# Two-layer decoder with cross-attention: a new order of the stages within a round

**Trace summary.** The page is one execution under the profiler, slowest core; times in us unless marked ns, Lnnn a source line. Parts: engine busy times, 40 slices in busy tenths (PEclk is TensorE's granted clock), DMA queues, the critical chain, the costliest instruction groups (busy, mean ns, idle before and its releaser), DMA issues.

```text
span 498.6 us, 16397 instructions
## 1 busy us (share of the span) xinstructions
PE 475.3 (95%) x7061; PEld 406.9 (82%) x7067; DVE 365.3 (73%) x820; ACT 321.6 (65%) x591; POOL 4.2 (1%) x15
## 2 busy tenths in 40 slices
PE   7999999999989999999999999899999999896897
PEld 7999999999878888878888888788888788684575
DVE  5576887887658755567966579966969975798973
ACT  4677787877566666677566566666667556445644
POOL 1000000000000000000000000000000000000000
PEclk9999999999999999999999999999999999988999
DMA  6376452200501211111111111111111100000000
GB/s 201 108 254 203 168 166 84 64 23 28 206 1 45 79 50 44 44 44 44 44 44 44 44 44 44 44 44 44 42 44 44 44 3 3 3 1 0 1 11 28
DMA packets 12236, 30.86 MB, mean 62 GB/s; under 512 B 1666, under 2 KB 4867, under 8 KB 11396
## 3 DMA queue, kind: packets, MB, share of 16 engines
q1 hardware_dynamic: 11716, 29.08, 18.2%
q0 software_dynamic: 192, 0.51, 0.3%
q10 hardware_dynamic: 256, 0.23, 0.1%
HBM read 29.35 MB, written 0.46 MB: 60 GB/s over the span
## 4 chain that ended last, share of the span: by engine, by line
PE 69%; DVE 20%; ACT 5%; issue 4%; DMA 1%; DVEq 0%; ACTq 0%
PE psb L1461 10%; PE psb L1451 9%; PE psa L1370 8%; PE psa L1522 8%; PE psb L1540 6%; PE psa L1383 4%; PE pst L1392 4%; PE psb L1423 3%; PE psa L1403 2%; ACT shared L628 2%; DVE shared L998 1%; DVE st L782 1%; PE pst L1607 1%; DVE scratch L972 1%; PE psb L1414 1%
## 5 line engine op out<-in xcount | busy, mean ns | idle before, releaser
L1461 PE MATMUL psb<-wkv,cx 128*125 128x256 f32 x576 | 80.3, 288 | 2.7 <-DVE kx L1004 2.7
L1451 PE MATMUL psb<-cx,wkv 128*128 128x500 f32 x276 | 74.5, 405 | 0.8 <-ACT vmem L471 0.8
L1461 PEld LDWEIGHTS psb<-wkv,cx 128*125 128x125 f32 x576 | 71.0, 186 | 4.9 <-DVE kx L1004 3.0
L471 ACT ACTIVATE vmem<-psb 125x512 f32<-125x512 f32 x45 | 26.8, 596 | 50.1 <-PE psb L1461 49.8
L1451 PEld LDWEIGHTS psb<-cx,wkv 128*128 128x128 f32 x276 | 48.3, 188 | 12.6 <-ACT vmem L471 1.1
L1522 PE MATMUL psa<-qb,kx 32*125 32x112 f32 x1536 | 54.7, 279 | 0.8 <-ACT shared L628 0.6
L998 DVE TENSOR_SCALAR shared<-shared,top 125x896 f32<-125x896 f32 x48 | 30.8, 683 | 32.8 <-ACT shared L628 32.6
L1522 PEld LDWEIGHTS psa<-qb,kx 32*125 32x125 f32 x1536 | 46.3, 183 | 8.3 <-issue 3.5
L628 ACT ACTIVATE shared<-psa 125x1792 f32<-125x1792 f32 x24 | 40.0, 1668 | 17.4 <-PE psa L1522 17.2
L1370 PE MATMUL psa<-cx 128*128 128x448 f32 x192 | 44.5, 382 | 0.7 <-ACT cx L362 0.7
L628 ACT ACTIVATE smem<-psa 125x1792 f32<-125x1792 f32 x23 | 38.3, 1667 | 9.4 <-PE psa L1522 9.4
(11 more groups left out here) (350 smaller groups left out, 833.7 us busy)
## 6 DMA issues: line engine op xcount, KB each, us to landing
ring<-ctx_t_dram SPq DMA_DIRECT2D x24, 500.0 KB, 3.4
whd<-wqk_dram SPq DMA_DIRECT2D x16, 256.0 KB, 2.7
qb<-wvp_dram SPq DMA_DIRECT2D x8, 256.0 KB, 2.8
whd<-wo_dram SPq DMA_DIRECT2D x16, 128.0 KB, 2.6
wraw<-w_dram SPq DMA_DIRECT2D x2, 1024.0 KB, 5.8
mats_sb<-mats_dram SPq DMA_DIRECT2D x1, 1536.0 KB, 8.1
wraw<-gate_dram SPq DMA_DIRECT2D x1, 1024.0 KB, 6.8
wraw<-up_dram SPq DMA_DIRECT2D x1, 1024.0 KB, 6.5
```

The lines of the kernel that those rows point to most:

```text
L471: nc.scalar.activation(vu[u % 2][:, 2 * r:2 * r + 2, :, 0:XD], bank[0:CT, :].rearrange("p (t h d) -> p t h d", t=2, d=XD), ACT.Copy).then_ ...
L1451: last = nc.tensor.matmul(bank[:, 0:UT], wkv[a][:, 0, c, m * P:(m + 1) * P], cx[b][u % 2][:, c, :], start=(a == b and c == 0), stop=(a == ...
L1461: last = nc.tensor.matmul(bank[0:CT, t * D:(t + 1) * D], cx[b][u % 2][:, c, a0:a0 + CT], wkv[a][:, 1, c, :], start=(a == b and c == 0), st ...
```

**Timings so far.**

| | before |
|---|---|
| median of 3 runs | 501.18 us (501.16 to 501.75) |
| profiled execution: span from first to last instruction | 498.6 us |
| PE busy | 475.3 us (95%) |
| PE weight loads busy | 406.9 us (82%) |
| DVE busy | 365.3 us (73%) |
| ACT busy | 321.6 us (65%) |
| mean granted TensorE clock, share of full speed | 0.992 |
| chain that ended last: PE, DVE, ACT | 69%, 20%, 5% |

**Computes.**

```python
k = proj(at, Wk, bk, T); v = proj(at, Wv, bv, T)      # at: context, (8, 1500, 256)
scores = einsum('bhsd,bhtd->bhst', q, k) / 4           # clipped, masked
probs = softmax(scores)
ctx = einsum('bhst,bhtd->bhsd', probs, v)
delta = layernorm(residual_scale * (ctx @ Wo.T + bo))
x = x + delta
# then, token by token: quantised gated FFN with a Hadamard transform,
# and the second layer: attention, context summary, FFN
```

**Modification.** The loop's order on TensorE becomes: scores, keys, early steps, values, late steps, weighted values of the round before. Values are projected into `A0`, the first bank of the scores, no longer into the keys' bank. So that this bank is read out early, the exponential is split: first bank, then the other three; its semaphore `s_ex` counts two a round. The next scores wait until the values have left `A0`. Moving keys is always ScalarE's work now; the three rounds with a silu still give the values' move to VectorE, and their rounding goes back to ScalarE, after the values' move as in all rounds. `take_raw` moves to the start of the round after. Most tail steps up to the sixth are called one round (or one place) later; steps from the seventh on keep their places.

```diff
-SILU = (16, 28, 40)
-BEHIND = (17, 29, 41)
+SILU = (17, 29, 41)
@@ scalar
 first:  -o == 2: root(2, t)                  +o == 3
 early:  -o == 1: move_ctxT(t)                +o == 2
         -o == 3: move_gB(t); move_xqT(t)     +o == 4
 late:   -o == 2: root(3, t)                  +o == 3
         -o == 4: back()                      +o == 5
             def exponential(s):
                 act.wait_ge(s_qk, s + 1)
                 if s >= 2:
                     act.wait_ge(s_pv, s - 1)
-                nc.scalar.activation(ex[s % 2], psa[0:CT, :, 0:448], ACT.Exp, scale=0.25).then_inc(s_ex, 1)
+                nc.scalar.activation(ex[s % 2][:, 0:1, :], psa[0:CT, 0:1, 0:448], ACT.Exp, scale=0.25).then_inc(s_ex, 1)
+                nc.scalar.activation(ex[s % 2][:, 1:4, :], psa[0:CT, 1:4, 0:448], ACT.Exp, scale=0.25).then_inc(s_ex, 1)
 
                 exponential(s)
-                if s >= 2 and s not in BEHIND and u + 1 < B * UPB:
+                if s >= 2 and u + 1 < B * UPB:
                     move_k(u + 1, r, kvb)
...
-                if r == 0 and s not in SILU and u + 2 < B * UPB:
-                    round_up(u + 2)
...
                 if s not in SILU and u + 1 < B * UPB:
-                    move_vu(u + 1, r, kvb)
+                    move_vu(u + 1, r, A0)
+                if r == 0 and u + 2 < B * UPB:
+                    round_up(u + 2)
@@ vector
 early:  -o == 2: centre_delta(t)             +o == 3
         -o == 4: scale_gate(t)               +o == 5
         -o == 6: butterfly 1 and 2           +o == 6: times_up(t); butterfly 0
 between: -o == 2: add_delta(t)               +o == 3
 late:   -o == 2: quantise(t)                 +o == 3
         -o == 5: times_up(t); butterfly 0    +o == 6: butterfly 1 and 2
             for s in range(PAIRS - 2):
+                if s % 6 == 1 and s > 1:
+                    take_raw(s // 6 - 1)
                 if s % 2 and s // 2 + 2 < B * UPB:
                     remainder(s // 2 + 2)
-                if s in BEHIND:
-                    take_k(s // 2 + 1, 1)
...
                 clip(s)
+                if s in SILU:
+                    take_vu(s // 2 + 1, s % 2)
...
                 weigh(s // 2, s % 2)
-                if s in SILU:
-                    take_vu(s // 2 + 1, s % 2)
-                    round_here(s // 2 + 2)
-                if s % 6 == 0 and s:
-                    take_raw(s // 6 - 1)
@@ tensor
 scores:
                 if pp:
-                    pe.wait_ge(s_ex, pp)
+                    pe.wait_ge(s_ex, 2 * pp)
+                    pe.wait_ge(s_vue, min(pp + 2, PAIRS))
 early:  -o == 1: turn_divided(t)             +o == 1: turn_context(t); o == 2: turn_divided(t)
         -o == 3: spread_scale, turn_xq       +o == 4
 late:   -o == 0: turn_context(t)
         -o == 1: project_o(t)                +o == 2
         -o == 3, 4: gate_up(t, 0), (t, 1)    +o == 4, 5
                 scores(s)
                 if s >= 2 and u + 1 < B * UPB:
-                    pe.wait_ge(s_vue, s + 2)
+                    pe.wait_ge(s_ke, s + 2)
                     project_k(u + 1, r, kvb)
-                if s:
-                    weighted_values(s - 1)
...
                 if u + 1 < B * UPB:
-                    pe.wait_ge(s_ke, max(s + 3, 4))
-                    if s == 1:
-                        pe.wait_ge(s_vue, 3)
-                    project_vu(u + 1, r, kvb)
+                    pe.wait_ge(s_ex, 2 * s + 1)
+                    project_vu(u + 1, r, A0)
...
                 for t in reversed(range(NT)):
                     late(t, s - 12 * (t + 1))
+                if s:
+                    weighted_values(s - 1)
```

More of the change, by code:

```diff
@@ L582, in first @@
             def first(t, o):
-                if o == 2:
+                if o == 3:
                     root(2, t)
@@ L590, in early @@
             def early(t, o):
-                if o == 1:
+                if o == 2:
                     move_ctxT(t)
-                if o == 3:
+                if o == 4:
                     move_gB(t)
@@ L605, in late @@
             def late(t, o):
-                if o == 2:
+                if o == 3:
                     root(3, t)
-                if o == 4:
+                if o == 5:
                     back()
@@ L819, in move_v @@
                 nc.vector.tensor_copy(v0[j % 2][:, 2 * g:2 * g + 2, :], A2[0:TT, :].rearrange("p (t d) -> p t d", t=2)).then_inc(s_ve, 1)
[L821 to L827, removed]
             def remainder(u):
@@ L991, in clip @@
             def clip(pp):
-                dve.wait_ge(s_ex, pp + 1)
+                if pp < PAIRS - 1:
+                    dve.wait_ge(s_ex, 2 * pp + 2)
                 for t in range(2):
                     if pp == PAIRS - 1:
-                        dve.wait_ge(s_ex, pp + 1 + t)
+                        dve.wait_ge(s_ex, 2 * pp + 1 + t)
                     key = TPU * (pp // 2 % UPB) + 2 * (pp % 2) + t
@@ L998, in clip @@
                     nc.vector.tensor_scalar(half, half, top[:, pp // 2 // UPB, key:key + 1], 1.0 / ECLIP, ALU.min, ALU.max).then_inc(s_clip, 1)
[L1001 to L1004, removed]
             def take_vu(u, r):
@@ L1008, in take_vu @@
                 dve.wait_ge(s_pv, 2 * (u - 2) + r + 1)
-                nc.vector.tensor_copy(vu[u % 2][:, 2 * r:2 * r + 2, :, 0:XD], kvb[0:CT, :].rearrange("p (t h d) -> p t h d", t=2, d=XD)).then_inc(s_vue, 1)
+                nc.vector.tensor_copy(vu[u % 2][:, 2 * r:2 * r + 2, :, 0:XD], A0[0:CT, :].rearrange("p (t h d) -> p t h d", t=2, d=XD)).then_inc(s_vue, 1)
             def divide(t):
@@ L1181, in early @@
                     divide(t)
-                if o == 2:
+                if o == 3:
                     centre_delta(t)
-                if o == 4:
+                if o == 5:
                     scale_gate(t)
                 if o == 6:
-                    butterfly(t, 1)
-                    butterfly(t, 2)
+                    times_up(t)
+                    butterfly(t, 0)
                 if o == 10:
@@ L1208, in late @@
             def late(t, o):
-                if o == 2:
+                if o == 3:
                     quantise(t)
-                if o == 5:
-                    times_up(t)
-                    butterfly(t, 0)
+                if o == 6:
+                    butterfly(t, 1)
+                    butterfly(t, 2)
                 if o == 7:
@@ L1681, in hidden @@
                 if t == 0:
-                    pe.wait_ge(s_ex, PAIRS + 1)
+                    pe.wait_ge(s_ex, 2 * PAIRS)
                 elif t == 1:
@@ L1692, in early @@
                 if o == 1:
+                    turn_context(t)
+                if o == 2:
                     turn_divided(t)
-                if o == 3:
+                if o == 4:
                     spread_scale(t)
@@ L1710, in late @@
             def late(t, o):
-                if o == 0:
-                    turn_context(t)
-                if o == 1:
+                if o == 2:
                     project_o(t)
-                if o == 3:
+                if o == 4:
                     gate_up(t, 0)
-                if o == 4:
+                if o == 5:
                     gate_up(t, 1)
```

**After the run.** New time over old: 1.0045, so close to no change.

| | before | after |
|---|---|---|
| median (4 runs each) | 501.17 us (500.87 to 501.75) | 503.76 us (502.95 to 503.97) |
| ratio, 95% interval | | 1.0045 (1.0030 to 1.0059) |
| profiled execution: span | 498.6 us | 501.1 us |
| idle of the weight loads ahead of the weighted values, put to "issue" | 14.6 us in 42 waits | 1.7 us in 5 waits |

The account below looks back on a forecast made before the run. It took TensorE to set the pace of the 46 rounds. About 16 us gained less 12 us lost in tail steps gave net 4 us, so 497 us, with 489 to 506 holding it 8 times in 10.

Parts of the forecast that it names:

- TensorE sets the pace of the 46 rounds: Between 150 and 440 us all waits of TensorE's instructions come to some 8 us, so removing waits wins little.
- 0.29 us a round, 13 us, read from a gap of 0.35 us in the weight loads: Keys followed directly by values avoid most of 0.35 us idle after the keys: 0.29 us in 46 rounds, 13 us.
- Another 3.5 us from two waits that go: TensorE's wait of 2.7 us for a key bank moved by VectorE and one of 0.8 us would go.
- 12 us lost by tail steps in three tiles: Tail steps stand 0.9 us earlier in the round, the chains feeding them stay as long: 12 us lost.
- the turn of the hidden activations: Tile's eighth step: TensorE comes about 1.5 us sooner and waits for VectorE, 1.4 us of new wait, in three tiles.
- the quantised input and the small steps: Quantised input loses about 1.7 us a tile; context, Hadamard and projection of the first layer's output about 1 us together.
- The way to the other side: Idle moves to the values-weighted values join: 3.5 us won, tail loses 12, near 509 us; slower by over 0.2%: 0.28.

**Why the prediction was wrong.**

**The main cause of the measured outcome.** The kernel became 0.45% slower because the new order saves 0.19 us in each plain round (4.98 against 5.17 us), some 8.4 us over the 44 rounds that project keys, and loses 11.6 us in three places, taken against rounds that save 0.19:

- Rounds 12 to 17, 24 to 29 and 36 to 41, where a tile's first steps run: 5.5 us (they grew by 0.08, 0.95 and 1.06 us instead of shrinking by 1.14 each). In the second and third tile, 4.3 of the 5.5, VectorE sets the pace. Shifting the steps by one round puts the new tile's quantising and the earlier tile's summary and norms back to back: rounds 28 and 29 hold 14.77 us of VectorE's work in 15.75 us, where it was 11.88 in 12.68, and round 27 holds 3.45 us where it was 6.41. Moving ScalarE's root out of the way left those two rounds at 15.76 us; taking 0.5 us of VectorE's work out of each of rounds 27 and 28, by weighing 20 context columns instead of 500, brought them to 14.75. In the first tile, 1.2 of the 5.5, no earlier tile stands behind, and TensorE comes too soon: with the weighted values put first round 16 fell from 7.96 to 7.07 us, and no round behind it gave that back.
- Rounds 20, 32 and 44, where the quantised hidden activations are turned: 3.5 us (6.80 against 5.81 us each). VectorE delivers 4.2 us after the keys began in the kernel before and 4.3 in the kernel after, but TensorE now has 0.9 us less to do first. With the weighted values put ahead of the turn in these rounds alone they took 5.88 us, and the kernel's ratio to the one before fell from 1.0045 to 1.0009.
- Rounds 0 to 11: 2.6 us, of which 2.0 in rounds 0 and 1. There no keys stand between scores and values, and the values wait for the first exponential and the scores for the values' move. With the values of these two rounds in the keys' bank they fell from 4.31 and 4.36 to 3.14 and 3.63 us, though by round 12 only 0.7 us of that was left. Another 0.7 us is a stop in the scores of round 7 (5.71 us against 4.97).

8.4 saved less 11.6 lost is 3.2 us longer, 3.3 by the traces. The profiled spans differ by 2.5 us, since the end behind the rounds took 0.9 us less in the profile after, at a mean granted clock of 0.98 against 0.95, and the start 0.1 more.

**Step by step.**

- *TensorE sets the pace of the 46 rounds.* It fits plain rounds. It fails in rounds 28, 29, 40 and 41 after the change: there it is VectorE.
- *0.29 us a round, 13 us, read from a gap of 0.35 us in the weight loads.* This is the term that failed most: it measured 0.19 us, 8.4 in all over the 44 rounds (not 46) that project keys. The gap did vanish, but a gap in the loads is not idle time of the array. The Trainium skill, "TensorE: Matmul & The Clock Gate", section "Step-by-step: what each phase is for", says that loads can be pulled ahead of matmuls still in flight. The trace agrees: after the change the first values' load starts at 192.31, while the keys' matmuls still run, and the first values' matmul at 192.54. From the keys' start to the next stage's first matmul it is 1.47 us instead of 1.55, so of the gap of 0.35 us 0.08 was won there, and 0.11 behind the values.
- *Another 3.5 us from two waits that go.* They went, and only the smaller, 0.8 us for ScalarE's `vmem`, came off: the two rounds that had it shrank by 0.43 and 0.77 us. The larger, 2.7 us for keys moved by VectorE in rounds 29 and 41, was a sign that VectorE was late there; after the change the same lateness shows in the same two rounds as 2.0 us of values waiting for the first bank's exponential and 1.4 us of scores waiting for the values' move.
- *12 us lost by tail steps in three tiles.* Near in sum, 9.0 us in these places. For the turn of the hidden activations the mechanism held: 1.4 us forecast, 1.2 measured a tile (the forecast's own parts, 0.9 us less work ahead and 0.29 saved at the joint, add up to 1.2). For the quantised input and the small steps the forecast was 8.1, the measured loss 5.5; in the first tile the reason holds, for tiles two and three it is another one: not that TensorE comes too soon, but that VectorE is full. With the weighted values put first in rounds 16, 28 and 40, these shrank by 0.8 to 0.9 us, and what rounds 28 and 40 gave came back in rounds 29 and 41: in the run that had this and two more edits, and full clock there, rounds 28 and 29 took 15.76 us together, as without the edit.
- *The start* was not thought of: 2.6 us.
- *The way to the other side* had the idle time moving to the next joint, for 509 us. It did not: from the values to what follows them it is 1.51 us instead of 1.62, and the loads of the weighted values stand idle for 1.7 us in 5 waits, where it was 14.6 in 42. The missing third of the saving was not moved; most of the gap had not been idle time of the array.

So the losses were forecast at about their size, 12 against 11.6, in part by luck, since 2.6 of the 11.6 lie where nothing was forecast and 4.3 have another reason; the gain was forecast at twice its size, 16 against 8.4. The sign hung on the gain.

What stays open: the stops of 0.2 to 0.8 us in the middle of the scores, above all in round 7, for which the waits name no releaser; what the traces show of them stands in the last section. The joint's 0.19 us is read from the traces; the run that was to isolate it, with the weighted values between keys and values again, took 523.5 us because the next scores then waited 0.78 us a round for the values' move. Less that wait its plain round would be some 5.2 us, an estimate near the 5.17 of the old order.

**What to carry to other kernels.**

A gap in the weight loads is best taken as an upper bound of what closing it brings (0.19 of 0.35 us here): measure from the first matmul of one stage to the first of the next. Before a tail of dependent steps is shifted against the main loop, add up each engine's busy time round by round, since an engine at 72% over the whole span can be at 94% in the two rounds that matter, as VectorE was even before the change; there a wait that went away came back under another name. A bank that is shared needs work behind it as long as its move (0.78 us of wait in each round where it had none), and the first and last rounds, where some stage is missing, have to be looked at by themselves.

**What the runs showed of the hardware.**

In the run with weighted values first in rounds 16, 28 and 40, values in round 29 waited 1.8 us, PE was busy 2.22 of 4 us, and then the granted clock fell for part of the next 4 us (columns: length, PE, PEld, DVE, ACT, POOL, clock, share of DMA, GB/s):

```profile
310.00:314.00 4.00, 2.22 (x24) 1.54 (x20) 3.79 (x10) 1.30 (x5) 0.00 (x0) 1.00 0.02 4
314.00:318.00 4.00, 4.00 (x64) 3.73 (x67) 3.93 (x9) 3.95 (x5) 0.00 (x0) 0.62 0.01 2
```

The mean of 0.62 is a mix of full clock and half, 2.4 and 1.2 GHz. The weight loads of the weighted values in this stretch took 1.40 us instead of 0.85, and rounds 28 and 29 16.59 us, where 15.75 was the pace that VectorE sets. In the run with three places put back at once (this one, the turn of the hidden activations, and the values of rounds 0 and 1) the same wait in round 29 was followed by a clock of 1.00, and that of round 41 by 0.57: such a wait was followed by the lower clock in some cases and not in all, and where it was, it cost more than its own length.

TensorE also stopped in the middle of a round's scores, with no engine to wait for: ten times, for 0.20 to 0.76 us of its weight loads, in the profiles of the kernel after and of six variants of it. There was none in the kernel before, none with the split exponential alone, and none with the weighted values between keys and values in all rounds. In the kernel after it is round 7:

```profile
179.34 0.94 PEld L1509 LDWEIGHTS psa<-qb,kx 32*125 32x125 f32 x27
180.76 0.30 PEld L1509 LDWEIGHTS psa<-qb,kx 32*125 32x125 f32 x5 [0.48 <-issue]
```

The places are fixed: round 7 after 27 or 28 of the 32 loads in all seven profiles, round 3 after 5 loads in the two with the values of rounds 0 and 1 in the keys' bank, round 31 after 10 loads in the one with ScalarE's root moved. Each stop ended 1.2 to 1.6 us after a transfer of 16 KB on a queue of kind `instruction` had landed; here it began at 178.12 and landed at 179.51. There are 56 such transfers, one for about 259 of the 14,505 instructions recorded for TensorE. So waiting for program code is a likely cause; no run tested it.
